# GNN and mixture of experts: the last batch's stores behind the first round, three early banks, no clears in step 0

## The chip, the cores and the metric

One Trainium2 chip, one of its cores. The metric is the device time of one execution of the program in microseconds (us), median of the runs; lower is better. The engines are TensorE (PE, its weight loads PEld), VectorE (DVE), ScalarE (ACT), GpSimd (POOL) and SyncE (SP), which here only issues transfers.

## What is computed

`x` has 8 batches of 1024 rows of 128; `adj` is 8 x 1024 x 1024 of 0 and 1. Cut to what matters:

```
masks = [punct == 1 & aug != 1, aug == 1]          # both are adj: the first is empty
deg   = max(masks.sum over i, 1)
conv(x) = x @ w_root + b + sum_r (mask_r^T @ x / deg_r) @ w_rel[r]
x = x + elu(conv2(elu(conv1(layernorm(x)))))       # the graph part
# the experts, on z = layernorm(x): 16 of them, 128 -> 256 -> 128, two per row
top, idx = top_k(z @ gate_w + gate_b, 2);  w = softmax(top)
expert_e(z) = relu(z @ w1[e] + b1[e]) @ w2[e] + b2[e]
y = z + sum_k w_k * expert_{idx_k}(z)
x = x + layernorm(y) * gamma + beta
```

## The kernel before

Each engine runs an order written out by hand, and semaphores join them. There are two phases.

**The graph phase** has steps 0 to 8. Step i runs the first convolution of batch i and the second of batch i-1. A batch's `adj` comes in four loads of 1 MB (pairs 0 to 3, `adj_load`), from which DVE and POOL (ACT for the last batch) make masks; PE multiplies with them. SP's queue runs ahead by a batch: `step_loads(b, pieces)`, which runs during step b-1, loads `x` of batch b, copies it on, stores the residual of batch b-3 (`keep_x1`), loads pairs 0 and 1, clears some pieces of the experts' input areas in HBM (`clear`, 48 pieces of 256 KB in all, since slots that no row falls into must hold zeros), stores the normalised rows of batch b-3 over `xhat2` (`keep`, which waits at line 292 for ACT to normalise them), and loads pairs 2 and 3. `per` is 7, so that b = 1 to 6 clear seven pieces each and b = 7 six.

**The experts' phase** works in groups of 3, 2, 2 and 1 batches. Rows are sorted by expert into tiles of 128: POOL scatters the rows of the batches into the input areas, SP loads quads of four tiles (`xs_load`, two buffers, the load of quad q waits until PE has transposed quad q-2), and after the experts POOL gathers the outputs again, for DVE and ACT to combine. There are 24 octs of eight tiles. For tile s PE runs `up` (two products of two passes each, four matmuls, line 731) into one of the PSUM banks `UPB`, ACT puts bias and ReLU over it into `hid` (line 980), and PE then runs `down(s - 2)` (line 712), whose result DVE stores as `ysb` (line 1407). At r = 1 and r = 5 of an oct PE transposes the next quad (line 697), which ACT copies out (line 857).

The first four octs (`EARLY`) run while the last batches are still routed: their gate products, ranks, counts and placings stand between the tiles in each engine's `routing(s)`, and need the PSUM banks `TR` 2 and `GP`. So the up products have two banks there, `UPB[r % 2]`, and wait until ACT is done with tile s-2; from the fifth oct on they have four, where oct 4 keeps the tight wait (`tight`). The last batch is normalised by ACT in tiles 2 to 5 (line 934).

SP's order at the start of the experts' phase, lines 396 to 414: the first three quads, then

```python
            xs_load(2, 0, 0)
            keep(NB - 1)
            keep_x1(NB - 1)
            for g in range(NG):
```

The loop over the groups calls `oct_io(o)` for each oct: `xs_load(2o+3)`, `y_store(2o)`, `xs_load(2o+4)`, `y_store(2o+1)`. `keep(7)` waits until ACT has normalised all of the last batch; `y_store(q)` waits for DVE's four results of quad q.

Of the kernel before, what the change touches and what calls it, by code (L numbers as in the profile page):

```python
# [5 lines left out]
def gnn_moe_kernel(nc, x_d, adj_d, w_rel1_d, w_root1_d, b1g_d, w_rel2_d, w_root2_d, b2g_d,  # L6
# [6 lines left out]

    NB, N, H = x_d.shape
    E, _, F = w1_d.shape
    P = 128
    T = N // P
# [15 lines left out]
    OCT = 8  # L33
# [23 lines left out]
    with ctx:  # L57
# [6 lines left out]
        def sem(name):  # L64
            return ctx.enter_context(nc.semaphore(name))
# [111 lines left out]
        UPB = [AG[:, 0, :], AG[:, 1, :], TR[:, 2, :], GP[:, :]]  # L177
        EARLY = 4

        conv_w_in, w_in = sem("conv_w_in"), sem("w_in")
        w1_in, w2_in, b2_in = sem("w1_in"), sem("w2_in"), sem("b2_in")
# [15 lines left out]
        act_xT, act_hT, act_yT = sem("act_xT"), sem("act_hT"), sem("act_yT")  # L198
# [19 lines left out]
        dve_wc, pe_up, act_h = sem("dve_wc"), sem("pe_up"), sem("act_h")  # L218
# [8 lines left out]
        def wait(eng, s, v):  # L227

            if isinstance(v, int) and v <= 0:
                return  # L230
            eng.wait_ge(s, v)
# [43 lines left out]
        def _(sp):  # L275
# [14 lines left out]
            def keep(b):  # L290

                sp.wait_ge(act_xh2, (b + 1) * T)
                sp.dma_start(xhat2[:, bass.ds(b * T, T), :].rearrange("p t d -> p (t d)"),
                             xn2[:].rearrange("p t d -> p (t d)")).then_inc(xh2_kept, 16)

            def keep_x1(b):

                sp.wait_ge(dve_h, pair_no(1, b + 1, PAIRS - 1) + 1)
                sp.dma_start(x1_d[:, b * T:(b + 1) * T, :], x1b[:]).then_inc(x1_kept, 16)
# [14 lines left out]
            def step_loads(b, pieces):  # L314

                load_x(b)
                copy_x(b)
                if b > 2:
                    keep_x1(b - 3)
                for p in range(2):  # L320
                    adj_load(b, p)
                clear(pieces)
                if b > 2:
                    keep(b - 3)
                for p in range(2, PAIRS):
                    adj_load(b, p)
# [15 lines left out]
                adj_load(0, p)  # L342
            sp.wait_ge(pool_const, N_CONST)
            pieces = [(g, z) for g in range(NG) for z in range(ZEROINGS[g])]
            per = -(-len(pieces) // (NB - 1))
            for b in range(1, NB):
                step_loads(b, pieces[(b - 1) * per:b * per])
            keep_x1(NB - 3)
            sp.wait_ge(dve_mask, NB * PAIRS)
            sp.wait_ge(act_mask, PAIRS)  # L350
# [26 lines left out]
            def oct_io(o, g, u=None, following=None):  # L377

                g3, g4 = following or (g, g)
                if g3 < NG:
                    xs_load(2 * o + 3, g3, 1)
                y_store(2 * o, g, 0)
                if g4 < NG:
                    xs_load(2 * o + 4, g4, 0)
                if u is not None:
                    out_store(o - C0 - 2, u)
                    x1_load(o - C0)
                y_store(2 * o + 1, g, 1)  # L390

            def arrived(g):

                sp.wait_ge(scattered[g], 16 * KSEL * T * GROUPS[g])
# [4 lines left out]
            sp.dma_start(w2b2[:, :, B2C:B2C + H], b2_d.partition_broadcast(P)).then_inc(b2_in, 16)  # L399
            keep(NB - 2)  # L400
            xs_load(2, 0, 0)
            keep(NB - 1)
            keep_x1(NB - 1)
            for g in range(NG):
                start, end = O0[g], O0[g + 1] - 2
                for o in range(start, end):
                    if o == C0 - 2:
                        x1_load(0)
                        x1_load(1)
                    oct_io(o, g, o % 2 if o >= C0 + 2 else None)  # L410
                if g + 1 < NG:
                    arrived(g + 1)
                for u in range(2):
                    oct_io(end + u, g, u if end >= C0 + 2 else None, following=(g + u, g + 1))
# [89 lines left out]
        def _(pe):  # L504
# [210 lines left out]
                                         start=(half == 0), stop=(half == FH - 1))  # L715
                m.then_inc(pe_y, 1)

            def oct(o, last=False, early=False, tight=False):
                if o % 2 == 0:
                    before[:] = experts_before(o * OCT)  # L720
                ex = before[o % 2 * OCT:]
                for r in range(OCT):
                    u, t = r // QT, r % QT
                    if t == 0:
                        pe.wait_ge(act_xsT, o * 2 + u + 1)
                    s = o * OCT + r
                    pe.wait_ge(dve_wc, s + 1)
                    wait(pe, act_h, s - (1 if early or tight else 3))
                    bank = UPB[r % 2 if early else r % 4]
                    for half in range(FH):  # L730
                        m = nc.tensor.matmul(bank[:, half * P:(half + 1) * P],  # L731
                                             wc[:, r, half * P:(half + 1) * P],
                                             xsT[:, u, t * P:(t + 1) * P], start=True, stop=True)
                    m.then_inc(pe_up, 1)
                    if s == LAG:
                        pe.wait_ge(w2_in, 16 * FH)
                        pe.wait_ge(dve_v, 2 * NB * PAIRS)
                    if s >= LAG:
                        down(s - LAG, (r - LAG) % OCT, ex[r])
                    if early:  # L740
                        routing(s)
                    if s == 1:
                        pe.wait_ge(act_yT, NB * 2 - 2)
                    if r == 1:
                        slot_transposes(o * 2 + 1, 1)
                    if r == 5 and not last:
                        slot_transposes(o * 2 + 2, 0)
# [7 lines left out]
                oct(o, early=True)  # L755
            pe.wait_ge(dve_tiles, NG)
            pe.wait_ge(dve_cnt, NG)
            oct(EARLY, tight=True)
            for o in range(EARLY + 1, O0[NG] - 1):
                oct(o)  # L760
            oct(O0[NG] - 1, last=True)
# [6 lines left out]
        def _(act):  # L768
# [204 lines left out]
            def oct(o, last=False, early=False):  # L973
                for r in range(OCT):
                    s = o * OCT + r
                    act.wait_ge(pe_up, s + 1)
                    wait(act, pe_y, s - 3)
                    bank = UPB[r % 2 if early else r % 4]
                    for half in range(FH):
                        m = nc.scalar.activation(hid[:, r % 4, half, :], bank[:, half * P:(half + 1) * P],  # L980
                                                 ACT.Relu, bias=wc[:, r, B1C + half:B1C + half + 1])
                    m.then_inc(act_h, 1)
                    if early:
                        routing(s)
                    if r == 1:
                        slot_evac(o * 2 + 1, 1)
                    if r == 5 and not last:
                        slot_evac(o * 2 + 2, 0)
                    if o >= C0 and r in GATED:
                        gated(o - C0, GATED[r])  # L990
                    if o > C0 and r == 1:
                        combine_rstd(o - C0 - 1)
                    if o > C0 and r in NORMED:
                        combine_norm(o - C0 - 1, NORMED[r])
# [553 lines left out]
```

## Time and profile before

| | |
|---|---|
| median of 3 runs | 578.91 us (576.7 to 580.8) |
| profiled execution | 577.94 us, of it span 576.2 us |
| mean granted TensorE clock | 0.926 |
| busy: PE, DVE, POOL, ACT | 465.9, 432.9, 358.7, 327.0 us |
| the chain that ended last | PE 34%, DVE 28%, issue 12%, DMA 10%, ACT 9%, POOL 4% |
| moved by DMA | 120.04 MB, mean 208 GB/s |

Times within the trace count from the start of the span. Steps 0 to 8 of the graph phase fill the first 290 us or so, the experts' octs run to about 528 us, and the rest is the last gathers and their combination.
### The profile page before, as it was taken

How to read it: one execution, taken by the hardware profiler on the slowest of the kernel's cores; microseconds unless marked ns; L12 is line 12 of the kernel's file. 1: busy time of each engine (PE TensorE's matmuls, PEld its weight loads, DVE VectorE, ACT ScalarE, POOL GpSimd, SP SyncE). 2: the span in 40 equal slices, each digit the busy share in tenths (PEclk: the TensorE clock that was granted, in tenths of full speed). 3: DMA queues.
4: the chain of work that ended last, by engine and by line, in shares of the span. 5: the costliest groups of instructions: out<-in, count | busy, mean ns of one | idle time of the engine just before them, and what ended most of it. 6: DMA issues, size and time to landing. Idle time of an engine off the chain costs nothing.

```text
span 576.2 us, 13083 instructions
## 1 busy us (share of the span) xinstructions
PE 465.9 (81%) x3793; PEld 448.6 (78%) x3793; DVE 432.9 (75%) x1819; ACT 327.0 (57%) x902; POOL 358.7 (62%) x354
## 2 busy tenths in 40 slices
PE   2768999999998898988868889999998889888000
PEld 2668989999898888888757878999998888788000
DVE  4575796989898897877585785445479899889775
ACT  3133446453645436664445556677788888888433
POOL 2374645464544468777776377767777777377770
PEclk9797999999999989798987999999999999999555
DMA  7798887888789783666826245666856777586641
GB/s 197 251 315 265 285 257 268 267 279 262 274 260 307 219 301 131 233 201 199 240 98 207 79 143 161 179 180 168 228 157 182 219 212 210 158 225 174 176 127 42
DMA packets 127572, 120.04 MB, mean 208 GB/s; under 512 B 8432, under 2 KB 111120, under 8 KB 127376
## 3 DMA queue, kind: packets, MB, share of 16 engines
q1 hardware_dynamic: 117568, 101.73, 56.8%
q0 software_dynamic: 8192, 16.79, 10.3%
q10 hardware_dynamic: 1744, 0.69, 0.7%
q8 instruction: 33, 0.54, 0.4%
q14 instruction: 35, 0.29, 0.2%
HBM read 69.37 MB, written 41.94 MB: 193 GB/s over the span
## 4 chain that ended last, share of the span: by engine, by line
PE 34%; DVE 28%; issue 12%; DMA 10%; ACT 9%; POOL 4%; SPq 1%; DVEq 1%; POOLq 0%; ACTq 0%
PE AG L712 11%; DMA adj_st<-in_adj 7%; PE AG L538 6%; PE AG L731 6%; POOL gath L480 4%; DVE vv L1112 4%; DVE st L1055 3%; PE TR L697 3%; PE GP L731 2%; ACT xn L797 2%; DVE sm L1103 2%; PE TR L731 2%; DVE mm_ L1128 2%; ACT hid L980 2%; DVE ysb L1407 2%
## 5 line engine op out<-in xcount | busy, mean ns | idle before, releaser
L470 POOL DMA_INDIRECT expert_inputs<-xhat,pos x128 | 125.8, 983 | 53.1 <-issue 38.6
L480 POOL DMA_INDIRECT gath<-expert_outputs,pos x128 | 126.0, 984 | 49.3 <-issue 47.3
L712 PE MATMUL AG<-w2b,hid 128*128 x768 | 122.5, 283 | 10.8 <-DVE ysb L1407 7.3
L712 PEld LDWEIGHTS AG<-w2b,hid 128*128 128x128 f32 x768 | 102.3, 194 | 15.6 <-issue 15.0
L538 PE MATMUL AG<-zp,mask_even 128*128 128x258 f32 (+1 forms) x512 | 80.7, 302 | 10.1 <-DVE vv L1112 6.1
L980 ACT ACTIVATE hid<-AG,wc 128x128 f32<-128x128 f32 x224 | 70.2, 369 | 30.8 <-PE AG L731 30.7
L1407 DVE TENSOR_TENSOR ysb<-AG,w2b 128x128 f32<-128x128 f32 x192 | 54.6, 284 | 42.1 <-PE AG L712 40.9
L538 PE MATMUL AG<-zp,mask_odd 128*128 128x258 f32 (+1 forms) x512 | 80.5, 302 | 5.9 <-DVE vv L1112 3.7
L731 PE MATMUL AG<-xsT,wc 128*128 128x128 f32 x448 | 71.4, 283 | 15.2 <-ACT hid L980 9.9
L835 ACT ACTIVATE ee<-vv,neg 128x256 f32<-128x256 f32 x64 | 32.6, 509 | 81.0 <-DVE vv L1112 80.1
L538 PEld LDWEIGHTS AG<-zp,mask_even 128*128 128x128 f32 x512 | 68.5, 199 | 12.3 <-issue 11.0
L538 PEld LDWEIGHTS AG<-zp,mask_odd 128*128 128x128 f32 x512 | 68.3, 198 | 8.5 <-issue 3.8
L731 PEld LDWEIGHTS AG<-xsT,wc 128*128 128x128 f32 x448 | 60.5, 196 | 17.7 <-issue 13.4
L1257 DVE COPY wc<-w1b 128x258 f32 x195 | 59.4, 305 | 18.6 <-ACT hid L980 14.3
L447 POOL TENSOR_SCALAR mask_even<-adj_st 128x1024 fp32r<-128x1024 int32 x14 | 41.7, 2980 | 41.1 <-DMA adj_st<-in_adj 29.5
L447 POOL TENSOR_SCALAR mask_odd<-adj_st 128x1024 fp32r<-128x1024 int32 x12 | 34.5, 2875 | 26.6 <-DMA adj_st<-in_adj 18.5
L457 POOL TENSOR_SCALAR xh<-xb,rstd,nmr 128x128 f32<-128x128 f32 x60 | 28.8, 493 | 32.5 <-DVE nmr L1082 29.1
L857 ACT ACTIVATE xsT<-TR 128x512 f32<-128x512 f32 x48 | 28.6, 597 | 20.3 <-PE TR L697 20.0
L1103 DVE TENSOR_TENSOR sm<-AG,hs 128x256 f32<-128x256 f32 x64 | 26.7, 417 | 17.2 <-ACT hs L829 17.0
L1112 DVE SCALAR_TENSOR_TENSOR vv<-sm,rdeg,AG 128x128 f32<-128x128 f32 x128 | 38.4, 340 | 1.0
L829 ACT ACTIVATE hs<-AG 128x256 f32<-128x256 f32 x64 | 23.9, 373 | 22.4 <-PE AG L542 22.1
L697 PE MATMUL TR<-ident,xs 128*128 128x128 f32 x192 | 29.8, 279 | 2.8 <-DMA xs<-expert_inputs 2.8
(153 smaller groups left out, 945.9 us busy)
## 6 DMA issues: line engine op xcount, KB each, us to landing
adj_st<-in_adj SPq DMA_DIRECT2D x32, 1024.0 KB, 7.2
expert_inputs<-zero SPq DMA_DIRECT2D x48, 256.0 KB, 8.0
xs<-expert_inputs SPq DMA_DIRECT2D x48, 256.0 KB
expert_outputs<-ysb SPq DMA_DIRECT2D x48, 256.0 KB
xhat<-in_x SPq DMA_DIRECT2D x8, 512.0 KB, 8.2
residual<-x1b SPq DMA_DIRECT2D x8, 512.0 KB, 4.5
xhat<-xn SPq DMA_DIRECT2D x8, 512.0 KB
out<-h SPq DMA_DIRECT2D x16, 256.0 KB, 4.0
```

The source lines that it names most:

```text
L447: nc.gpsimd.tensor_scalar(mask[parity][:, 2 * p + 1, :, :], adj_st[:, p % 2, :, P:2 * P], 1, None, ALU.is_equal).then_inc(pool_mask, 1)
L470: pool.indirect_dma_start(xs_d[g][:, :], bass.IndirectOffsetOnAxis(ap=pos[:, b, k, t:t + 1], axis=0), xhat2[:, b * T + t, :], None).then_i ...
L480: pool.indirect_dma_start(gath[c % 4][:, t * KSEL + k, :], None, y_d[g][:, :], bass.IndirectOffsetOnAxis(ap=pos[:, n // T, k, n % T:n % T ...
L538: nc.tensor.matmul(o[:, 0:width], mask[parity][:, j, k, :], zp[c][:, k, 0:width], start=(k == 0), stop=(k == T - 1))
L697: m = nc.tensor.transpose(TR[:, u, t * P:(t + 1) * P], xs[:, u, t, :], ident[:])
L712: m = nc.tensor.matmul(YB[r % 2][:, 0:H], hid[:, r % 4, half, :], w2b2[:, bass.ds(e, 1), half * H:(half + 1) * H] .rearrange("p o c -> p ( ...
L731: m = nc.tensor.matmul(bank[:, half * P:(half + 1) * P], wc[:, r, half * P:(half + 1) * P], xsT[:, u, t * P:(t + 1) * P], start=True, stop ...
L980: m = nc.scalar.activation(hid[:, r % 4, half, :], bank[:, half * P:(half + 1) * P], ACT.Relu, bias=wc[:, r, B1C + half:B1C + half + 1])
L1103: m = link(V.tensor_tensor(sm[:, r], ag[:, :, H:2 * H], hs[:, r, :, :], ALU.add))
L1112: m = V.scalar_tensor_tensor(vv[:, r, j, :], sm[:, r, j, :], rdeg[parity][:, 2 * p + j, :], ag[:, j, 260:260 + H], ALU.mult, ALU.add)
L1257: V.tensor_copy(wc[:, r % OCT, :], w1b1[:, bass.ds(e, 1), :].rearrange("p o c -> p (o c)"))\
L1407: V.tensor_tensor(ysb[:, u, r % QT, :], YB[r % 2][:, 0:H], w2b2[:, bass.ds(e, 1), B2C:B2C + H].rearrange("p o c -> p (o c)"), ALU.add).the ...
```

## The change

Three edits.

- SP's queue: `keep(7)` and `keep_x1(7)`, the stores of the last batch, stand behind `oct_io(0)` and no longer ahead of it.
- Up banks: a function `up_bank(s)` names the bank of tile s. Tiles 0 to 11 alternate between two, tiles 12 to 31 go round three (the third is `TR` 2), and from tile 32 on four. PE waits for the last earlier tile in the same bank (`last_in_bank`), and at tile 14, the first in the third bank, for ACT's last evacuation of that bank. The `tight` wait of oct 4 goes.
- Clears: `per` becomes 8, and they begin with b = 2. Step 0 has none, steps 1 to 6 (b = 2 to 7) eight each.

```diff
+        def up_bank(s):
+            if s < 12:
+                return s % 2
+            return s % 3 if s < EARLY * OCT else s % 4
+
+        def last_in_bank(s):
+            return max([q for q in range(max(0, s - 8), s) if up_bank(q) == up_bank(s)], default=-1)
...
             pieces = [(g, z) for g in range(NG) for z in range(ZEROINGS[g])]
-            per = -(-len(pieces) // (NB - 1))
+            per = -(-len(pieces) // (NB - 2))
             for b in range(1, NB):
-                step_loads(b, pieces[(b - 1) * per:b * per])
+                step_loads(b, pieces[(b - 2) * per:(b - 1) * per] if b > 1 else [])
...
             xs_load(2, 0, 0)
-            keep(NB - 1)
-            keep_x1(NB - 1)
             for g in range(NG):
...
                     oct_io(o, g, o % 2 if o >= C0 + 2 else None)
+                    if o == 0:
+                        keep(NB - 1)
+                        keep_x1(NB - 1)
...
-            def oct(o, last=False, early=False, tight=False):
+            def oct(o, last=False, early=False):
...
-                    wait(pe, act_h, s - (1 if early or tight else 3))
-                    bank = UPB[r % 2 if early else r % 4]
+                    wait(pe, act_h, last_in_bank(s) + 1)
+                    if s == 14:
+                        pe.wait_ge(act_yT, NB * 2)
+                    bank = UPB[up_bank(s)]
...
-            oct(EARLY, tight=True)
+            oct(EARLY)
...
-                    bank = UPB[r % 2 if early else r % 4]
+                    bank = UPB[up_bank(s)]
```

## Rows read from the trace of the kernel before

**Rows 1.** The first line of the profile page

```profile
span 576.2 us, 13083 instructions
```

**Rows 2.** The chain that ended last, 305 to 351 us: start, us, what

```profile
305.61 0.77 ACT xn L934 x2
306.39 0.49 SPq L293
...
307.56 6.10 DMA xs<-expert_inputs
...
313.79 1.06 PE TR L697 x4
314.85 0.85 PE AG L731 x4
315.70 0.85 PE AG L712 x4
316.56 0.84 PE TR L508 x4
...
350.48 0.44 PE TR L697 x4
```

**Rows 3.** The timeline of PE: start, us, line, operation, out, in, count, idle before

```profile
310.28 0.70 PE L712 MATMUL AG<-w2b,hid 128*128 x4
...
320.56 0.18 PE L572 MATMUL GP<-carry,onesb 128*128 128x16 bf16 x1 [0.98 <-DVE carry L1198]
...
327.98 0.64 PE L697 MATMUL TR<-ident,xs 128*128 128x128 f32 x4
```

**Rows 4.** Stretches: PE, PEld, DVE, ACT, POOL busy us (count), PE clock, DMA share, GB/s

```profile
307.00:311.00 4.00, 3.98 (x35) 3.77 (x33) 3.35 (x31) 2.95 (x10) 3.09 (x4) 1.00 0.93 294
...
313.80:317.60 3.80, 3.80 (x26) 3.74 (x26) 0.49 (x2) 1.22 (x3) 0.26 (x1) 0.55 0.63 190
317.60:323.60 6.00, 5.02 (x48) 4.83 (x44) 3.73 (x20) 3.36 (x10) 0.00 (x0) 1.00 0.07 18
```

**Rows 5.** The timeline of SP's queue in the first round

```profile
287.51 0.36 SPq L364 DMA_DIRECT2D xs<-expert_inputs  x1
...
313.06 0.36 SPq L369 DMA_DIRECT2D expert_outputs<-ysb  x1
```

**Rows 6.** The timeline of DVE: the sum of one-hots that the ranks matmuls read

```profile
312.37 0.23 DVE L1180 TENSOR_TENSOR m<-m 128x128 bf16<-128x128 bf16 x1
```

**Rows 7.** The matmuls of line 731, 306 to 352 us: idle PE before, times

```profile
  ACT hid L980: 1.5, 2
```

**Rows 8.** The timeline of SP's queue in steps 0 and 1

```profile
30.32 7.05 SPq L312 DMA_DIRECT2D expert_inputs<-zero  x7
...
41.56 2.43 SPq L287 DMA_DIRECT2D adj_st<-in_adj  x2
...
54.87 4.45 SPq L312 DMA_DIRECT2D expert_inputs<-zero  x7
68.13 4.31 SPq L287 DMA_DIRECT2D adj_st<-in_adj  x2
```

**Rows 9.** The first masks made from adj pair 2, of DVE and of POOL

```profile
47.17 0.69 DVE L1145 TENSOR_SCALAR mask_odd<-adj_st 128x1024 fp32r<-128x1024 int32 x1 [2.48 <-DMA adj_st<-in_adj]
...
73.76 2.77 POOL L447 TENSOR_SCALAR mask_even<-adj_st 128x1024 fp32r<-128x1024 int32 x1 [2.84 <-DMA adj_st<-in_adj]
```

**Rows 10.** Stretches around the clears of steps 0 and 1, columns of rows 4

```profile
39.00:42.00 3.00, 1.89 (x11) 1.89 (x12) 1.96 (x3) 1.82 (x4) 3.00 (x2) 0.79 1.00 386
...
67.60:69.60 2.00, 2.00 (x20) 1.99 (x18) 1.15 (x3) 0.98 (x2) 1.90 (x2) 1.00 0.14 34
```

**Rows 11.** The tile adj_st: its loads from issue to landing

```profile
DMA to landing us min/median/max: 5.2/7.2/15.9
```

**Rows 12.** The timeline of POOL: first gather of the third group

```profile
500.62 0.94 POOL L480 DMA_INDIRECT gath<-expert_outputs,pos  x1 [8.94 <-issue]
```

**Rows 13.** Waits of SP's queue, 80 to 240 us: us in total, times, longest

```profile
SPq L293 <- ACT xn L797: 53.2, 5, 14.7
```

## The prediction

> **What bounds the kernel now.** I read the page first, then the chain of waits in order of time, then the timelines of the engines that the chain names. The span is 576.2 us [rows 1]; PE is the busiest engine over the whole of it, so what a change is worth has to be read where PE, or the chain, stands still.
>
> The chain shows such a place in the first round of the experts. ScalarE (ACT) normalises the last two tiles of the last batch at 305.61 (two take 0.77 us). SP's queue has waited for just that (line 292), issues the store of the normalised batch at 306.39, then the store of the residual, and only at 307.56 the load of a quad of expert inputs, which lands 6.10 us later; PE's four transposes of that quad start at 313.79 [rows 2]. PE's timeline shows its last matmuls before that ending at 310.28 + 0.70 = 310.98 [rows 3]. So PE idled 313.79 - 310.98 = 2.81 us for a load of 256 KB that was late only because of what stood ahead of it in SP's queue. Its buffer was free long before: the load ahead of it left at 287.51 [rows 5], when PE's first quad had been transposed.
>
> The clock is the second half of the loss. The granted clock was 1.00 from 307 to 311 (2.4 GHz) and 0.55 as a mean from 313.8 to 317.6, near the lower level of 1.2 GHz [rows 4]: it fell after the idle. The chain lists four groups of four matmuls there at 1.06, 0.85, 0.85 and 0.84 us; such a group takes 0.44 us at the high level, at 350.48 [rows 2].
>
> The end hangs on this. POOL's gathers of the third group start at 500.62 [rows 12], once PE's outputs of that group are stored; POOL was free 8.94 us earlier. An earlier PE is therefore an earlier end, for as long as less than 8.94 us is asked of it.
>
> **The stores moved.** `keep(7)` and `keep_x1(7)` go behind the whole first `oct_io`. Then the load of quad 3 waits for PE's second group of transposes alone, which follows behind the up matmuls of tile 1, and for nothing of ACT. It leaves within a few microseconds of 287.51, and with 6.10 us to land it is there long before 311.
> - The wait that goes: 2.81 us.
> - The slow stretch: 1.06 + 0.85 + 0.85 + 0.84 = 3.60 us at the low level, against 4 x 0.44 = 1.76 at the high one: 1.84 us. Lower bound 0 (the clock falls all the same).
> - What may be late next: VectorE (DVE) did not wait for the load and isn't moved by it. Its sum of one-hots, which the ranks matmuls read, is done at 312.37 + 0.23 = 312.60 [rows 6]; the new PE reaches those matmuls at 310.98 + 1.76 = 312.74. Given back: 0, with 0.14 us to spare. From there DVE waits for PE, not the other way, up to the counts matmul at 320.56 [rows 3], which waits 0.98 us for DVE in both forms; so it comes at 320.56 - 4.65 = 315.91.
> - Behind the moved stores stands the load of quad 5. The second store of outputs leaves at 313.06 in both forms, since DVE's result for it is not held up by PE; issuing the two moved stores took 307.56 - 306.39 = 1.17 us. Quad 5's load leaves at 313.06 + 0.36 + 1.17 = 314.6 [rows 2, 5]. With the two stores ahead of it a load took 6.10 us: it lands at 320.7. PE transposes quad 5 at 327.98 now [rows 3], at 323.3 then: 2.6 us of cover.
> - The stores' own readers: the scatter of the last batch stands behind the two batches ahead of it in POOL's queue, and the residual is read much later. Cost 0; the cover is tens of microseconds.
>
> Together 2.81 + 1.84 = 4.65 us, between 2.8 and 4.65.
>
> **Three banks from tile 12.** Tiles 12 to 31 take `s % 3`, and tiles 32 to 39 lose the tight wait. This lets the up matmuls of tile s start before ACT has finished tile s-2. But the next thing in PE's order, `down(s - 2)`, needs the same tile of ACT (line 709). A wait for ACT is not removed, it is at most filled with one up group of 0.44 us. From 306 to 352 us up matmuls waited for ACT twice, 1.5 us in all [rows 7]. So the gain lies between 0 and 2 x 0.44 = 0.9 us. I take 0: the other stalls of PE there are for DVE, which the banks leave alone. The added wait at tile 14 is for an evacuation that ACT does in tile 11; PE is three tiles past that. Cost 0.
>
> **The clears.** Seven pieces leave step 0 and come back as one more in each of steps 1 to 5 and two more in step 6.
> - Step 0: SP issued seven clears from 30.32 to 37.37 and then waited, until the next load of `adj` at 41.56 [rows 8]; so no issue time is on the path. The clears were still moving from 39 to 42 us, at 386 GB/s [rows 10]. The load issued at 41.56 was picked up by DVE at 47.17, 5.6 us later. In step 1 the same load was issued at 68.13 into a queue at 34 GB/s, and POOL picked it up at 73.76: 5.6 us as well [rows 8 to 10]. The clears ahead cost that load nothing. The shortest landing of an `adj` load is 5.2 us [rows 11], so 5.6 - 5.2 = 0.4 us is the most that one could win. I take 0, the case that the like load shows.
> - The Trainium skill (DMA: Bandwidth & Descriptors, section Queues, rings and completion order) says that a DMA engine consumes a ring's descriptors in their order, so that clears issued earlier on SP's row stand ahead of a later load. By that alone step 0 would shorten, and steps 1 to 6 would lengthen by the extra pieces. The two equal landings disagree for step 0: the queue had drained in time.
> - Steps 1 to 6: a piece of 256 KB at 386 GB/s takes 0.68 us. In step 1, the tightest, the queue carried 34 GB/s from 67.6 to 69.6 [rows 10]: two free microseconds, in which one piece fits. In the later steps SP's queue stands in `keep` waiting for ACT, 53.2 us in five waits [rows 13], about 10 us each, with nothing to transfer. Cost 0; without that cover 7 x 0.68 = 4.8 us.
>
> **The sum.** 577.94 us was the time of the profiled execution (its span and 1.74 us around it). 577.94 - 4.65 = 573.3. The median of the runs is 0.97 above that execution, so I give 578.91 - 4.65 = 574.3 us.
>
> **The rivals.**
> 1. The clock falls anyway. PE keeps short waits for DVE around 312 to 321; if it drops there, only the 2.8 us are won: 576.1. For it: how readily it fell at 313.8. Against it: from 317.6 to 323.6 PE was busy for 5.02 of 6.00 us, waits for DVE among the rest, and the granted clock was 1.00 [rows 4]. The Trainium skill (TensorE: Matmul & The Clock Gate, section A second HAM failure mode: psum-queue depth-cycling) describes a kernel whose clock swings because PE idles briefly between its groups; that rule speaks for this rival.
> 2. Step 0 does shorten. Two loads of `adj` and one of x follow the clears; at 0.4 us each, 1.2 us more: 573.1. Against it stand the equal landings. By its ring order the Trainium skill's page DMA: Bandwidth & Descriptors would have it so.
> 3. The banks fill both waits: 0.9 us more: 573.4.
> 4. The extra clears delay each next load: 4.8 us given back, 579.1, no change. Against it: the idle queue ahead of each next load.
> 5. The wait moves to quad 5, on the slower side. If its load lands over 323.3 - 314.6 = 8.7 us after issue, PE stands still at tile 17; from about 13 us on, the gain is gone. Were it 15.9 us, the longest landing of any `adj` load [rows 11], PE would wait 7.2 us and lose 1.8 to the clock: 574.3 + 9.0 = 583.3. Against it: a neighbour in the same company landed in 6.10 us.
>
> **How the numbers follow.** My forecast has 0.62; rivals 1 to 5 have 0.12, 0.08, 0.08, 0.05, 0.05. The predicted time is that of the likeliest, 574.3 us. The runs of before lie between 576.7 and 580.8, so a median can be some 1.5 us off. Rival 2 less 1.5 is 571.6, rival 1 with 1.5 on top is 577.6; 571.4 to 577.6 holds all but rivals 4 and 5 and the tails, some 0.15 to 0.2. One per cent, about what a measurement of this kernel can tell from no change, is 5.8 us: faster means under 573.1, slower over 584.7. Under 573.1 come a fifth of the forecast and half of rivals 2 and 3, together 0.2, and some of what I have not seen: 0.23. Over 584.7 comes only the worst of rival 5: 0.04. Within: 0.73.
>
> **What would show it.** Right: no wait of PE for expert inputs near 311 us, the load of quad 3 issued within a few microseconds of 287.51, a granted clock near 1.00 from 311 to 318, the counts matmul some 4.6 us earlier, the third group's gathers starting near 496. The up matmuls' waits for ACT about as before, the `adj` load after step 0 still landing in 5.6 us, and steps 1 to 6 as long as they were. Wrong: a wait of PE for expert inputs at tile 17 (rival 5), slow groups of matmuls after 311 in spite of no wait (rival 1), a span before 280 us that has moved by over a microsecond (rivals 2 and 4), or an earlier first round whose lead is gone by 500 us, which none of the rivals holds.

## The result, and the profile after

The kernel takes 575.66 us (median of 12 runs, 570.41 to 581.77) where the kernel before, run beside it on the same chip, takes 577.03 (median of 12, 574.28 to 580.80). The ratio is 0.9948 [0.9923, 0.9973]: 0.52% or 3.0 us faster, between 1.6 and 4.4 us. It leaves out two of the changed kernel's runs, 579.23 and 581.77 us, as more than 1.5% above its fastest; over all twelve runs of each the means are 575.40 and 577.56 us, 2.2 us apart, and the medians 1.4 us. So 3.0 us is the upper end of what this comparison gives, and three more comparisons stand below. The ratios and their intervals are those on record; they are not quotients of the medians beside them. A gain of 0.52% is less than one per cent, so no change by the bound set above, though its sign is clear. The profiled execution of the changed kernel was a long one of its runs, 579.23 us with a mean granted clock of 0.916 over the span; a second execution of the same kernel with a clock of 0.940 was profiled later and stands beside it. The two spans, from the first lines of their pages, answer to [rows 1]:

```profile
span 577.5 us, 13082 instructions
```

```profile
span 568.9 us, 13082 instructions
```

They lie 8.6 us apart with the same instructions. No difference between two single spans is therefore read as an effect below; the effects come from the timed runs, and the profiles say where they arise.

**The load of quad 3.** The timeline of SP's queue in the first round of the changed kernel (start, us, line, operation, out, in, count), against [rows 2, 5]:

```profile
292.23 2.82 SPq L374 DMA_DIRECT2D xs<-expert_inputs  x2
...
310.31 0.53 SPq L374 DMA_DIRECT2D xs<-expert_inputs  x1
...
317.67 0.52 SPq L303 DMA_DIRECT2D xhat<-xn  x1
318.23 0.59 SPq L309 DMA_DIRECT2D residual<-x1b  x1
318.86 1.06 SPq L374 DMA_DIRECT2D xs<-expert_inputs  x1
```

The loads of quads 2 and 3 leave together from 292.23. In the old order quad 3's left at 307.56, behind ACT's normalisation. Quad 4's leaves at 310.31, and the two moved stores stand at 317.67 and 318.23, ahead of quad 5's load at 318.86.

What PE waited for from 290 to 352 us of the changed kernel (engine, tile, line, what it waited for: us in total, times, longest):

```profile
PE AG L744 <- DVE wc L1270: 3.2, 2, 2.3
...
PE GP L583 <- DVE carry L1211: 2.0, 2, 1.0
PE AG L744 <- ACT hid L993: 1.6, 2, 1.2
PE AG L744 <- issue: 1.3, 1, 1.3
```

Lines left out name other waits of PE; none of them is for expert inputs, neither for quad 3 nor for quad 5. For ACT's `hid` PE waits 1.6 us, two times.

PE's timeline of the changed kernel (columns of [rows 3]):

```profile
310.07 1.06 PE L744 MATMUL AG<-xsT,wc 128*128 128x128 f32 x4
...
311.77 1.06 PE L744 MATMUL AG<-xsT,wc 128*128 128x128 f32 x4
...
313.89 0.61 PE L744 MATMUL AG<-xsT,wc 128*128 128x128 f32 x4
...
315.68 0.60 PE L708 MATMUL TR<-ident,xs 128*128 128x128 f32 x4
...
320.78 0.18 PE L583 MATMUL GP<-carry,onesb 128*128 128x16 bf16 x1 [0.98 <-DVE carry L1211]
```

The quad that PE stood still for before is transposed at 315.68 with nothing idle in front of it and in the short time, 0.60 us. The counts matmul at 320.78 waits 0.98 us for DVE, as it did before [rows 3]. But groups of 1.06 us stand just ahead, at 310.07 and 311.77: a low clock without any wait in front of it there. The group at 311.77 is the mark that the prediction set for its first rival: slow groups after 311 us in spite of no wait. The stretches of the same profile show how long it lasted (columns of [rows 4]: PE, PEld, DVE, ACT, POOL busy us with counts, PE clock, DMA share, GB/s):

```profile
301.00:307.00 6.00, 5.38 (x32) 5.03 (x31) 5.72 (x28) 3.00 (x10) 4.59 (x5) 0.50 0.16 55
307.00:311.00 4.00, 4.00 (x20) 4.00 (x20) 1.45 (x6) 2.40 (x7) 3.08 (x4) 0.50 0.21 64
311.00:318.00 7.00, 7.00 (x60) 6.99 (x60) 5.63 (x42) 3.99 (x12) 4.88 (x6) 0.83 0.40 120
```

The granted clock was 0.50 from 301 to 311, the lower level of 1.2 GHz, and came back to 2.4 GHz inside the third stretch; the prediction had asked for a clock near 1.00 from 311 to 318, and it was 0.83. In the second execution it was back earlier:

```profile
301.00:307.00 6.00, 5.79 (x37) 5.72 (x38) 4.82 (x15) 5.71 (x17) 4.60 (x5) 0.72 0.30 88
307.00:311.00 4.00, 3.96 (x35) 3.75 (x35) 3.77 (x33) 3.04 (x10) 2.96 (x4) 1.00 0.39 120
```

### The profile page after: what moved, and what is told of

Same layout as the page of the kernel before. It is cut to its first block, busy times and chain, and to the rows that moved or that the text cites. A ratio compares the mean times of both kernels' runs of the same rounds, so it can differ in the third digit from the quotient of the medians.

```text
span 577.5 us, 13082 instructions
## 1 busy us (share of the span) xinstructions
PE 467.1 (81%) x3793; PEld 450.8 (78%) x3793; DVE 431.3 (75%) x1819; ACT 327.1 (57%) x902; POOL 359.4 (62%) x354
## 4 chain that ended last, share of the span: by engine, by line
PE 38%; DVE 26%; issue 12%; ACT 9%; DMA 8%; POOL 4%; DVEq 1%; SPq 1%; POOLq 0%; ACTq 0%
PE AG L549 10%; PE AG L723 10%; DMA adj_st<-in_adj 6%; PE AG L744 5%; POOL gath L491 4%; DVE vv L1125 3%; PE TR L526 3%; DVE ysb L1420 2%; PE TR L708 2%; PE AG L551 2%; ACT xn L810 2%; DVE sm L1116 2%; DVE st L1068 2%; PE TR L744 2%; PE GP L744 2%
## 5 line engine op out<-in xcount | busy, mean ns | idle before, releaser
L549 PE MATMUL AG<-zp,mask_even 128*128 128x258 f32 (+1 forms) x512 | 83.5, 309 | 11.8 <-DVE vv L1125 7.2
L993 ACT ACTIVATE hid<-AG,wc 128x128 f32<-128x128 f32 x212 | 66.5, 369 | 29.1 <-PE AG L744 29.0
L549 PEld LDWEIGHTS AG<-zp,mask_even 128*128 128x128 f32 x512 | 71.3, 206 | 13.9 <-issue 12.5
L744 PE MATMUL AG<-xsT,wc 128*128 128x128 f32 x424 | 67.8, 284 | 14.5 <-ACT hid L993 10.0
L1270 DVE COPY wc<-w1b 128x258 f32 x195 | 59.0, 303 | 17.0 <-ACT hid L993 13.7
L744 PEld LDWEIGHTS AG<-xsT,wc 128*128 128x128 f32 x424 | 57.4, 197 | 16.9 <-issue 13.3
L1116 DVE TENSOR_TENSOR sm<-AG,hs 128x256 f32<-128x256 f32 x64 | 26.7, 418 | 17.9 <-ACT hs L842 17.5
L842 ACT ACTIVATE hs<-AG 128x256 f32<-128x256 f32 x64 | 24.0, 374 | 25.7 <-PE AG L553 25.1
L993 ACT ACTIVATE hid<-TR,wc 128x128 f32<-128x128 f32 x92 | 28.3, 362 | 1.8 <-PE TR L744 1.8
```

Of the source, the lines that this page charges most:

```text
L549: nc.tensor.matmul(o[:, 0:width], mask[parity][:, j, k, :], zp[c][:, k, 0:width], start=(k == 0), stop=(k == T - 1))
L744: m = nc.tensor.matmul(bank[:, half * P:(half + 1) * P], wc[:, r, half * P:(half + 1) * P], xsT[:, u, t * P:(t + 1) * P], start=True, stop ...
L1116: m = link(V.tensor_tensor(sm[:, r], ag[:, :, H:2 * H], hs[:, r, :, :], ALU.add))
L1270: V.tensor_copy(wc[:, r % OCT, :], w1b1[:, bass.ds(e, 1), :].rearrange("p o c -> p (o c)"))\
```

## The experiments

The question was which of the three edits carries the gain, and whether the sum that gave 4.65 us was right in both of its terms. The theory: only the moved stores matter, by the wait and by the slow stretch behind it. The rivals: the wait alone counts, since the clock falls for other reasons; the banks or the clears give or take some of it.

**The stores alone.**

```diff
             xs_load(2, 0, 0)
-            keep(NB - 1)
-            keep_x1(NB - 1)
...
                     oct_io(o, g, o % 2 if o >= C0 + 2 else None)
+                    if o == 0:
+                        keep(NB - 1)
+                        keep_x1(NB - 1)
```

> The kernel before with the move of the last batch's two stores alone. Theory (the prediction's sum): PE no longer waits 2.8 us for the quad of expert inputs and regains the slow stretch behind it, so 4.6 us less than before, a ratio of 0.992. Rival 1 (the clock falls anyway): 2.8 to 3.0 us less, 0.995, with the changed kernel's 3.0 us explained by this edit alone. Rival 4 (the clears give some back): 4.6 us less here, and the whole change's 3.0 us is this less 1.6 us that the clears cost.

Measured: 574.81 us against 577.61 for the kernel before, ratio 0.9976 [0.9946, 1.0005]. PE has no wait for expert inputs here either, and with two banks it waits as long for ACT as the first profile of the changed kernel with three:

```profile
PE AG L732 <- ACT hid L981: 1.6, 2, 1.2
```

The interval just touches one and leaves out the theory's 0.992; rival 1's 0.995 lies in it. What it says about the first round is taken up below, with the other orders beside it.

**The clears alone.**

```diff
-            per = -(-len(pieces) // (NB - 1))
+            per = -(-len(pieces) // (NB - 2))
             for b in range(1, NB):
-                step_loads(b, pieces[(b - 1) * per:b * per])
+                step_loads(b, pieces[(b - 2) * per:(b - 1) * per] if b > 1 else [])
```

> The kernel before with the clears moved from step 0 to steps 1 to 6 alone. Theory and rival 1: no change, a ratio of 1.000, the load of adj pair 2 after step 0 in 5.6 us. Rival 2 (step 0 shortens): about 1.2 us less, 0.998. Rival 4 (each extra clear delays the load behind it): 1.6 to 4.8 us more, 1.003 to 1.008.

Measured: 577.56 us, ratio 1.002 [0.9995, 1.0046]. SP's queue, and the mask of DVE that waits for the load of `adj` behind step 0's clears ([rows 8, 9] before):

```profile
41.48 2.13 SPq L287 DMA_DIRECT2D adj_st<-in_adj  x2
...
52.72 1.63 SPq L287 DMA_DIRECT2D adj_st<-in_adj  x2
```

```profile
46.75 0.69 DVE L1145 TENSOR_SCALAR mask_odd<-adj_st 128x1024 fp32r<-128x1024 int32 x1 [2.42 <-DMA adj_st<-in_adj]
```

The load issued at 41.48 is picked up at 46.75, after 5.27 us, against 5.6 before. That looks like a gain of 0.3 us, but the two other profiles with the clears still in step 0 have 5.26 (stores alone, 43.76 to 49.02) and 5.16 us (banks alone, 42.74 to 47.90), and the changed kernel 5.23 and 5.28: no gain that the order of the clears makes. Rival 2's 0.998 lies outside the interval, and so does the 4.8 us that rival 4 had in the prediction, a ratio of 1.008; its lower end, 1.003, does not, and has to be looked for in the profile. The traffic itself did go. The stretch that carried 386 GB/s [rows 10] is empty:

```profile
39.00:42.00 3.00, 1.97 (x13) 1.98 (x14) 2.01 (x3) 2.06 (x4) 3.00 (x2) 0.83 0.00 0
```

And the later steps did not grow. SP's loads for batch 2 leave at 52.72, and those for batch 7 at

```profile
203.08 3.43 SPq L287 DMA_DIRECT2D adj_st<-in_adj  x2
```

Between them lie five sets of eight clears and 203.08 - 52.72 = 150.36 us. Read in the same way, the three profiles with seven clears in each have 150.46 (before), 150.33 (stores alone) and 150.78 (banks alone), the two of the changed kernel 150.78 and 150.81. One more piece in each of these five sets has no price that shows. The sixth set, two pieces more, stands behind the loads of batch 7: from those to the first up matmul of tile 0 pass 88.8 us here, and 88.4 and 85.4 in the two profiles of the changed kernel. One kernel's two executions differ by as much, so this set's price is not seen in single profiles; the start of the experts' phase in all of them is compared below.

**The banks alone.**

```diff
-                    wait(pe, act_h, s - (1 if early or tight else 3))
-                    bank = UPB[r % 2 if early else r % 4]
+                    wait(pe, act_h, last_in_bank(s) + 1)
+                    if s == 14:
+                        pe.wait_ge(act_yT, NB * 2)
+                    bank = UPB[up_bank(s)]
...
-                    bank = UPB[r % 2 if early else r % 4]
+                    bank = UPB[up_bank(s)]
```

The last two lines are ACT's. The `tight` wait goes here too, as in the whole change.

> The kernel before with the up banks of the change alone. Theory: no change, a ratio of 1.000, since down of tile s-2 waits for the same tile of ACT right behind the up products. Rival 3 (the banks fill the waits for ACT): up to 0.9 us less, 0.998 to 0.999. A price of the third bank itself would show as over 1.001.

Measured: 578.81 us, ratio 1.0028 [0.9998, 1.0057]. No gain; whether the banks by themselves lose a microsecond is left open by the interval. Its profile keeps the wait for quad 3 (PE's timeline, as above):

```profile
312.06 1.09 PE L707 MATMUL TR<-ident,xs 128*128 128x128 f32 x4 [3.18 <-DMA xs<-expert_inputs]
...
315.15 0.22 PE L572 MATMUL GP<-m,tri 128*128 128x128 bf16 x1
```

**The changed kernel again**, with no edit, on the same chip as the three parts.

> The changed kernel once more, beside the parts on the same chip and for a second profile. All theories: 3.0 us less than before, a ratio near 0.995. If the clock's low stretches fall at other places in this profile than in the first one, and the 3.5 us by which the first profile's graph part was longer are not there, that lengthening belongs to one execution and not to the change; if they are there again, rival 4 gains.

Measured: 575.04 us against the same 577.61, ratio 0.9974 [0.9943, 1.0005], 1.5 us, which overlaps the first comparison's interval. It is the second execution of the section above.

**The stores and the clears, without the banks**: the first two diffs together.

> The change without its bank edit: stores moved, no clears in step 0. Theory: 2.3 us less than before, as the stores alone and the whole change, a ratio of 0.996. Rival (the banks cost the 1.4 us that they showed alone): 1 to 1.5 us less than the whole change, 0.993. Rival (the clears cost): as the theory or 0.5 us over it.

Measured: 574.40 us against 577.99, ratio 0.9942 [0.9919, 0.9965]. Without the banks the gain is as large as with them (0.9948), so the banks bring nothing that shows, as forecast; the rival's 0.993, by which they cost over a microsecond, lies in the interval as well and stays open. Stores alone, stores with clears, and the whole change (twice) lie at 0.9976, 0.9942, 0.9948 and 0.9974, the two kernels without the stores moved at 1.002 and 1.0028. All four with the moved stores are below every one without, and so are the two later versions below that have them moved, 0.9969 and 0.9989: the stores carry the gain. In us the four are 1.4, 3.4, 3.0 and 1.5, 2.3 on the mean.

**How much of it lies in the first round.** PE's timelines and POOL's, one profile each; the lines are the first up matmul of tile 0, the counts matmul and the first gather of the third group, us from the span's start (the last two columns are differences):

| kernel | first up | PE's wait for quad 3 | counts | from first up to counts | from first up to the gather |
|---|---|---|---|---|---|
| before | 289.03 | 2.81 | 320.56 | 31.53 | 211.59 |
| clears alone | 291.83 | 1.13 | 320.03 | 28.20 | 206.99 |
| banks alone | 289.60 | 3.18 | 318.47 | 28.87 | 207.81 |
| changed, first profile | 293.09 | 0 | 320.78 | 27.69 | 207.75 |
| changed, second profile | 289.87 | 0 | 314.97 | 25.10 | 203.52 |
| stores alone | 289.77 | 0 | 316.33 | 26.56 | 206.60 |
| stores and clears | 291.12 | 0 | 318.14 | 27.02 | 206.95 |

The three with the old order take 29.5 us on the mean from the first up matmul to the counts, the four with the new one 26.6: 2.9 us. The lead is still there at the third group's gathers, 208.8 - 206.2 = 2.6 us. By the first column the clears look dear: without clears in step 0 the first up matmul starts at 291.5 us on the mean, with them at 289.5. But the four later experiments keep the clears in step 0 too, and theirs starts at 290.68, 291.51, 293.76 and 291.34 us, 290.8 for all seven: the seven lie from 289.03 to 293.76, and the four without clears in step 0, from 289.87 to 293.09, lie within that. The difference is one between executions.

POOL had room for the lead, as [rows 12] had: its first gather of the third group in the second profile of the changed kernel and with the stores alone (idle before it in brackets)

```profile
493.39 0.94 POOL L491 DMA_INDIRECT gath<-expert_outputs,pos  x1 [8.34 <-issue]
```

```profile
496.37 0.94 POOL L481 DMA_INDIRECT gath<-expert_outputs,pos  x1 [9.85 <-issue]
```

**A longer wait.** The other way round: two more stores of 512 KB ahead of quad 3's load in the old order, so that it leaves later.

```diff
             keep(NB - 1)
             keep_x1(NB - 1)
+            for n in range(2):
+                sp.dma_start(more_d[:, n * T:(n + 1) * T, :], x1b[:]).then_inc(more_kept, 16)
...
+            sp.wait_ge(more_kept, 32)
```

The last line, at the program's end, waits for these stores to land.

> The kernel before, with two more stores of 512 KB (of the same residual tile, to a scratch area in HBM) behind keep_x1(7) and ahead of quad 3's load, so that the wait gets longer. Two such stores take 2 x 512 KB / 386 GB/s = 2.7 us of transfer. Theory now (the wait costs what it is, the clock is no part of it on the mean): PE waits 2.7 us longer for quad 3 than its 1.1 to 3.2 us in the three profiles with the order of before, and the time rises by about 2.7 us, a ratio near 1.005. Rival (the first sum: each long wait also costs a slow stretch of up to 1.8 us behind it): in the profile slow groups of matmuls behind the wait, and 3.5 to 4.5 us more, 1.006 to 1.008. Rival (the wait is slack that something later takes up anyway): no change, 1.000.

Measured: 581.04 us against 577.99, ratio 1.0054 [1.0028, 1.008], 3.1 us slower (1.6 to 4.6). Its chain (start, us, what), against [rows 2]:

```profile
307.85 0.80 SPq L407
308.69 1.23 SPq L407
309.97 6.13 DMA xs<-expert_inputs
...
316.23 1.09 PE TR L702 x4
```

Issuing the two stores took 0.80 + 1.23 us of SP's queue. The load behind them landed in 6.13 us, against 6.10 in [rows 2]; but the other two profiles of the old order, the clears alone and the banks alone, have

```profile
309.77 5.00 DMA xs<-expert_inputs
```

```profile
306.77 5.16 DMA xs<-expert_inputs
```

so 5.4 us is the mean with two stores ahead. PE waited 6.41 us for it:

```profile
316.23 1.09 PE L702 MATMUL TR<-ident,xs 128*128 128x128 f32 x4 [6.41 <-DMA xs<-expert_inputs]
...
318.82 1.06 PE L513 MATMUL TR<-ident,xn 128*128 128x128 f32 x4
...
321.74 0.61 PE L736 MATMUL AG<-xsT,wc 128*128 128x128 f32 x4
```

That is 4.0 us more than the mean wait of the three old-order profiles, (2.81 + 1.13 + 3.18) / 3 = 2.4 us, and 3.1 us (1.6 to 4.6) more time came out. Taking 2.4 us of wait away gave 1.4 to 3.4 us in the four comparisons. In both directions a microsecond of this wait is worth about one at the end. Neither needs a clock term beside it, though the first comparison's interval (1.6 to 4.4) leaves room for one of up to some 2 us. The experiment does not part its theory from the first rival: 1.005 and the rival's 1.006 to 1.008 both lie in its interval, and slow groups do stand behind the wait.

**The longer wait, filled.** 40 transposes of the identity in that wait keep PE at work without using their result.

```diff
+                    if s == 9:
+                        pe.wait_ge(act_xsT, 2)
+                        for n in range(40):
+                            nc.tensor.transpose(TR[:, 1, n % QT * P:(n % QT + 1) * P], ident[:], ident[:])
```

> The kernel with the longer wait (two more stores ahead of quad 3's load, PE's wait 6.4 us, 3.0 us slower than before), in which PE fills most of that wait with 40 transposes of the identity, 10 groups of four at 0.44 us, into the bank that quad 3's transposes overwrite; their result is not used. The load comes no earlier. Rival (each long wait also costs a slow stretch behind it, as the first sum had it): no slow groups behind the wait, and the time falls by 1.8 to 3.4 us against the longer wait, a ratio to before of 0.999 to 1.002. Theory (the clock's low stretches are not fewer on the mean, only elsewhere): as the longer wait, 1.005.

Measured: 578.77 us against 577.45, ratio 1.0027 [1.0003, 1.0052]. That is half of the loss of the longer wait, but the two intervals overlap from 1.0028 to 1.0052, and this one holds the theory's 1.005 as well as the rival's 1.002. PE's timeline:

```profile
310.45 4.53 PE L752 MATMUL TR<-ident 128*128 128x128 f32 x40
317.54 0.63 PE L702 MATMUL TR<-ident,xs 128*128 128x128 f32 x4 [2.56 <-DMA xs<-expert_inputs]
...
319.11 1.06 PE L513 MATMUL TR<-ident,xn 128*128 128x128 f32 x4
...
322.23 0.61 PE L736 MATMUL AG<-xsT,wc 128*128 128x128 f32 x4
```

With 2.56 us of the wait left, the quad behind it ran in 0.63 us, where it took 1.09 behind 6.41 us of idle time. The clock then fell all the same, at 319.11, and was back at 322.23. From the first up matmul to the counts this profile takes 32.8 us, the unfilled one 33.1. The filling takes the slow groups away directly behind the wait, and brings some of them back 1.6 us later. What the slow groups behind a wait of 2.4 us are worth at the end isn't settled by it.

**Two attempts at the next wait.** The low clock ahead of quad 3 stands behind another wait, which all the profiles so far have: PE waits 2.2 to 2.4 us at tile 3 for DVE's copy of its weights (`wc`). Both attempts start from the stores alone. The first moves the last batches' routing three tiles down on PE and DVE, so that less stands ahead of the copy:

```diff
-                if s == 4:
+                if s == 7:
                     ranks(NB - 3, NPLACED)
...
-                for at, b in ((0, NB - 3), (6, NB - 2), (18, NB - 1)):
+                for at, b in ((3, NB - 3), (9, NB - 2), (21, NB - 1)):
```

> The stores moved, and the routing of the last three batches (DVE's choosing, placing; PE's ranks, counts and gate products) three tiles later, so that at tiles 0 to 2 DVE has only the copies of weights, the results and the last batch's normalising. In all six profiles PE waits 2.2 to 2.4 us for DVE's copy of the weights of tile 3, and the granted clock is low right behind that. Theory: that wait is what starts the slow stretch of the first round, so it goes or shrinks, tiles 3 to 9 run at the high level, and the time falls by 2 to 5 us below the stores alone: a ratio to before of 0.988 to 0.993. Rival (the work is only shifted; PE waits for DVE three tiles later as long as before, and the clock falls there): as the stores alone, 0.996. Rival (POOL's scatter, which starts some 3.5 us later in the round, becomes the bound): slower than the stores alone, 0.998 or more.

Measured: 576.90 us against 577.99, ratio 0.9969 [0.9947, 0.9991], no more than the stores gave. The wait stayed (the matmul, and PE's longest waits from 285 to 352 us):

```profile
299.80 1.22 PE L732 MATMUL AG<-xsT,wc 128*128 128x128 f32 x4 [2.23 <-DVE wc L1258]
```

```profile
PE AG L732 <- issue: 4.5, 2, 3.4
PE AG L732 <- DVE wc L1258: 3.3, 2, 2.2
```

The routing was not what the copy stood behind. Moving it also brought 4.5 us at "issue" (idle time for which the profile shows no cause), against 1.3 with the stores alone. The second attempt makes the copies of tiles 3 to 5 ahead of time as well, in DVE's last step of the graph part:

```diff
-                for r in range(AHEAD):
+                for r in range(2 * AHEAD):
                     copy_weights(r, r, ex[EPAD + r])
...
-                    copy_weights(s + AHEAD, r + AHEAD, ex[EPAD + AHEAD + r])
+                    if s >= AHEAD:
+                        copy_weights(s + AHEAD, r + AHEAD, ex[EPAD + AHEAD + r])
```

> The stores moved, the routing three tiles later, and DVE copies the weights of six tiles instead of three in its last step of the graph part. DVE's copy for tile 3 then is no longer behind the 1.3 us in which it reads the experts' numbers. Theory: PE's wait of 2.2 us for the weights of tile 3 goes; PE next waits for DVE's first result at down of tile 2, about 1 us; so 1 to 2 us less than the stores with the routing later (0.997), a ratio to before of 0.993 to 0.995. Rival (the wait only changes its name, since that first result comes behind the same reading): 0.997. Rival (the clock stays high in tiles 3 to 9 as well): 0.988 to 0.991.

Measured: 577.42 us against 577.45, ratio 0.9989 [0.9952, 1.0026]. The longest waits of PE, 285 to 352 us:

```profile
PE AG L732 <- ACT hid L981: 4.6, 3, 1.8
PE AG L732 <- issue: 4.4, 2, 3.3
```

and the granted clock there (columns as above):

```profile
301.00:307.00 6.00, 4.92 (x48) 4.45 (x46) 5.56 (x32) 4.38 (x14) 4.78 (x5) 1.00 0.36 100
307.00:311.00 4.00, 4.00 (x38) 4.00 (x38) 1.57 (x7) 2.07 (x6) 3.08 (x4) 1.00 0.37 118
```

The wait for `wc` at tile 3 is gone, and the clock stays at 2.4 GHz through the stretch that was slow. But PE now waits 4.6 us for ACT, where the routing moved by itself had 1.1; the 4.4 us at "issue" were there already. From the first up matmul to the counts, which stand three tiles later in both, pass 27.9 us, against 28.4 with the routing moved alone. The wait changed its name; the interval shows no time that came of it. With the clock at 2.4 GHz the round was 0.5 us shorter, but with other waits in it, so this is no test of the clock alone.

## Why the prediction was right, and where it was not

**The time and its sign.** 575.66 us lies in the range of 571.4 to 577.6, and the 3.0 us stay under the one per cent that was given 0.73. But the point is nearer than its sum deserves: 574.3 was 578.91, a median of three runs, less 4.65; the median of twelve runs of the same kernel is 577.03. That median lies in the range too, so the time alone tests little. The start was 1.9 us too high and the gain too large, and that the two offset each other in part is luck. The gain is the better measure, 3.0 us (1.6 to 4.4) in the first comparison and 2.3 on the mean of four, against 4.65.

**The stores, the wait.** Right as a mechanism. The load left with its neighbour at 292.23, PE waits for no expert inputs, and the same lead is found 180 us later. Its size came from one execution: 2.81 us there, 1.13 and 3.18 in two other profiles of the same order.

**The stores, the slow stretch: this is the step that failed.** "3.60 us at the low level against 1.76: 1.84 us" was counted in full on top of the wait. The 3.60 us run from the start of the first group to the end of the fourth, while 0.44 us is the step from one fast group to the next. Read alike, from the start of quad 3's transposes to the start of the ranks matmuls behind the four groups, it is 317.20 - 313.79 = 3.41 us before:

```profile
317.20 0.25 PE L562 MATMUL GP<-m,tri 128*128 128x128 bf16 x1
```

The clears alone have the same four groups at the high level behind a wait of 1.13 us, in 316.70 - 314.91 = 1.79 us:

```profile
314.91 0.63 PE L697 MATMUL TR<-ident,xs 128*128 128x128 f32 x4 [1.13 <-DMA xs<-expert_inputs]
...
316.70 0.22 PE L562 MATMUL GP<-m,tri 128*128 128x128 bf16 x1
```

The banks alone take 315.15 - 312.06 = 3.09 us. So the slow stretch cost 1.62, 0 and 1.30 us in the three profiles, 1.0 on the mean and not 1.84; with the waits it makes 4.4, 1.1 and 4.5, a mean of 3.4 us.

The profile that was read is also the longest of its order in the first round: 31.53 us against 28.20 and 28.87. For that one execution the sum comes out: 31.53 - 4.65 = 26.9 us to the counts, and the new order has 26.6 on the mean. It was taken as the gain of every execution, and the mean of the old order is 29.5.

There are slow groups ahead of quad 3 as well, which the sum left out. The clock falls behind the wait for `wc` at tile 3 in all seven profiles of the table, and comes back at different times. The stretches of the clears alone, with 1.13 us of wait, and of the banks alone, with 3.18:

```profile
301.00:307.00 6.00, 6.00 (x34) 5.94 (x35) 4.42 (x15) 3.43 (x10) 4.74 (x5) 0.50 0.17 57
```

```profile
301.00:307.00 6.00, 5.86 (x52) 5.65 (x51) 5.45 (x20) 6.00 (x19) 4.58 (x5) 0.99 0.18 66
```

In the four profiles of the new order the first group of four matmuls back at 0.60 or 0.61 us starts at 306.36 (changed, second), 307.25 (stores alone), 309.53 (stores and clears) and 313.46 us (changed, first). Counted from the first up matmul that is 16.5, 17.5, 18.4 and 20.4 us, and the first round takes 25.1, 26.6, 27.0 and 27.7, in the same order. In the old order it starts at 303.30 (banks alone), 307.16 (before) and 310.94 (clears alone), 13.7, 18.1 and 19.1 us from the first up matmul, with 28.9, 31.5 and 28.2 us: no such order.

That a slow stretch ahead of quad 3 is hidden in the wait for it, and shows once the wait goes, is seen in one pair: counted in the same way, the clears alone have PE ready for the quad 2.7 us later than the banks alone (21.95 against 19.28 us), and the quad 0.6 us later (23.08 against 22.46). It is not seen in the profile before, where PE was ready at 21.95 too and the quad came at 24.76. So whether a part of the second term was moved rather than won is argued, not shown; no run set the clock by itself. The mean granted clock over the timed runs would fit: 0.929 with the stores alone, 0.931 with stores and clears and 0.932 for the changed kernel again, against 0.930, 0.929 and 0.930 for the kernel before beside them.

**The counts matmul "some 4.6 us earlier".** In the single pair of profiles it is 320.78 against 320.56, since the graph part of the changed kernel's first profile ran 4 us longer. The second profile starts its first up matmul at 289.87 against 289.03, so those 4 us belong to one execution, not to the clears. Counted from there, the lead is 2.9 us on the means. The third group's gathers, forecast near 496, start at 500.84 in the first profile and at 493.39 in the second.

**What may be late next.** Right: DVE's `carry` is waited for 0.98 or 0.99 us in each of the seven profiles, and PE has no wait for quad 5, whose load leaves at 318.86 behind the two stores, in any of the four profiles with them moved. Rival 5 is out.

**Banks and clears.** Both were put at 0. For the clears the landing, the empty stretch at 39 us and the unchanged 150.3 to 150.8 us bear it out, with the starts of the experts' phase above; rival 2 falls, and rival 4 at its 4.8 us. The Trainium skill (DMA: Bandwidth & Descriptors, section Queues, rings and completion order) has an engine consume a ring in its order; here clears worth 386 GB/s ahead of a load cost it nothing that shows, since 5.6, 5.26 and 5.16 us with them stand beside 5.27, 5.23 and 5.28 without. For these loads it counted when the queue got to issue. For the banks, PE's waits for ACT from 290 to 352 us are 1.6 (stores alone) and 1.3 us (stores and clears) with two banks, 1.6 and 3.5 in the two profiles of the changed kernel with three: nothing that three banks take out. Stores with clears reach 0.9942 without them; rival 3 falls, and a small cost of the banks stays open.

**Rival 1.** Its number, 2.8 us, is nearer to what was measured than the forecast's. Its mechanism is not what the profiles have: it let the clock fall between 312 and 321 us, and there the groups ran in 0.61 us from 313.89 on. The clock was low ahead of that, behind the wait at tile 3; the slow group at 311.77, which the prediction took as this rival's mark, is the end of that stretch. The Trainium skill (TensorE: Matmul & The Clock Gate, section A second HAM failure mode: psum-queue depth-cycling) has the clock swing with short idle times between groups of matmuls; in the changed kernel's rows here it fell behind the one wait at tile 3, and the short waits for DVE from 314 to 321 us left it at 2.4 GHz.

No version tried beats the changed kernel by more than the intervals hold; the one without the banks equals it within the intervals, with less code.

## What to carry to other kernels

Read in what order a queue issues: a load of 256 KB was late because of what the queue's own order made it wait for, and moving two lines took that wait of PE, 2.4 us as a mean, out. When a sum takes a wait and the slow clock behind it from one execution, profile the same kernel again first: here the wait was 1.1 to 3.2 us and the slow stretch 0 to 1.6 us, and the profile that was read had the longest first round of the three. And before a lead is carried to the end, look whether the engines behind it have room for it, as POOL had here with 8 to 10 us.

## What was not expected of the hardware

The low clock lay at other places in two executions of one kernel. The profiles of the changed kernel, 577.5 and 568.9 us, have 0.89 and 0.98 as granted clock from 200 to 290 us, with the same instructions:

```profile
200.00:290.00 90.00, 78.38 (x606) 75.77 (x607) 68.39 (x300) 45.74 (x97) 65.80 (x69) 0.89 0.68 223
```

```profile
200.00:290.00 90.00, 74.35 (x625) 71.49 (x626) 70.48 (x310) 47.85 (x102) 68.48 (x71) 0.98 0.68 224
```

Nearly three times the effect under study lies between two executions, so only many runs show it.

The other is how little two more stores of 512 KB in a queue, issued within 2.1 us ahead of a load of 256 KB, added to its landing. By their bytes at 386 GB/s the author had put 2.7 us on it. The load landed in 6.13 us (longer wait) and 6.69 us (longer wait, filled), against 6.10, 5.00 and 5.16 with two stores ahead: 1.0 us more on the means.

```profile
310.71 6.69 DMA xs<-expert_inputs
```

The 2.0 us that their issue took in the queue cost the load more than that.
